# Router logits of a mixture-of-experts block from fp16 parts, with VectorE's work beside the first expert tiles laid out anew

**Profiler page.** The page is one execution under the profiler, slowest core; times in us unless marked ns, Lnnn a source line. Parts: engine busy times, 40 slices in busy tenths (PEclk is TensorE's granted clock), DMA queues, the critical chain, the costliest instruction groups (busy, mean ns, idle before and its releaser), DMA issues.

```text
span 1788.8 us, 44464 instructions
## 1 busy us (share of the span) xinstructions
PE 1657.4 (93%) x16182; PEld 1367.8 (76%) x16183; DVE 1327.1 (74%) x2636; ACT 832.5 (47%) x1634; POOL 704.6 (39%) x622
## 2 busy tenths in 40 slices
PE   3469997999999999789998999999999999999997
PEld 2447675666667667579997888899999999999886
DVE  2559997999999999779769877555555555555786
ACT  2135553555555555445543666444444444444442
POOL 1177766666676776533104774000000000000476
PEclk9779998999999999889999999999999999999998
DMA  7051020010000000032442765211111111111466
GB/s 216 23 137 54 21 69 20 23 67 22 21 21 39 20 20 20 20 122 85 158 137 85 265 228 172 72 53 47 47 48 52 47 47 47 47 47 53 137 203 178
DMA packets 101205, 142.53 MB, mean 80 GB/s; under 512 B 9720, under 2 KB 87880, under 8 KB 100680
## 3 DMA queue, kind: packets, MB, share of 16 engines
q1 hardware_dynamic: 92392, 118.87, 21.0%
q0 software_dynamic: 7872, 21.51, 3.7%
q10 hardware_dynamic: 832, 0.64, 0.1%
HBM read 87.62 MB, written 53.36 MB: 79 GB/s over the span
## 4 chain that ended last, share of the span: by engine, by line
PE 47%; DVE 4%; issue 2%; POOL 2%; DMA 1%; ACT 0%; POOLq 0%; DVEq 0%; SPq 0%; ACTq 0%
PE f_ps L1396 8%; PE f_ps L1397 7%; PE f_ps L1398 7%; PE f_y L1410 7%; PE f_y L1409 7%; PE f_y L1408 7%; POOL f_arena L1888 2%; PE f_t L1360 1%; DVE f_hl L1582 1%; PE f_logits L1367 1%; DVE f_hh L1580 1%; DMA out_dram<-f_arena 1%; PE f_pairs L1377 1%; DMA f_arena<-y_rows,slot 1%; DVE wr L1101 0%
## 5 line engine op out<-in xcount | busy, mean ns | idle before, releaser
L750 POOL TENSOR_TENSOR wr<-wr,head_of 128x1312 f16<-128x1312 f16 x130 | 305.7, 2371 | 125.7 <-DVE wr L817 118.8
L1489 ACT ACTIVATE f_hf<-f_ps,b1T_r,scale_r 128x256 f32<-128x256 f32 x384 | 196.1, 561 | 303.4 <-PE f_ps L1398 303.4
L1888 POOL DMA_INDIRECT f_arena<-y_rows,slot x82 | 85.6, 1044 | 600.5 <-DMA y_rows<-f_out 570.5
L1489 ACT ACTIVATE f_hf<-f_ps,b1T_s,scale_s 128x256 f32<-128x256 f32 (+1 forms) x336 | 169.1, 556 | 196.1 <-PE f_ps L1398 131.3
L1396 PE MATMUL f_ps<-f_xh,wr 128*128 128x256 f16 x768 | 209.3, 273 | 0.2 <-issue 0.2
L1408 PE MATMUL f_y<-wr,f_hh 128*128 x768 | 209.3, 273 | 0.0
L1398 PE MATMUL f_ps<-f_xh,wr 128*128 128x256 f16 x768 | 209.3, 273 | 0.0
L1410 PE MATMUL f_y<-wr,f_hl 128*128 x768 | 209.3, 273 | 0.0
L1409 PE MATMUL f_y<-wr,f_hh 128*128 x768 | 209.3, 273 | 0.0
L1397 PE MATMUL f_ps<-f_xl,wr 128*128 128x256 f16 x768 | 209.3, 273 | 0.0
L1396 PE MATMUL f_ps<-f_xh,w1s 128*128 128x256 f16 (+1 forms) x672 | 181.9, 273 | 7.1 <-DVE f_xl L1573 7.1
(11 more groups left out here) (287 smaller groups left out, 3788.8 us busy)
## 6 DMA issues: line engine op xcount, KB each, us to landing
f_arena<-in_L_ffn_W_r_dram SPq DMA_DIRECT2D x64, 512.0 KB, 5.0
slot_rows<-wr SPq DMA_DIRECT2D x16, 784.0 KB, 3.7
f_rows<-slot_rows SPq DMA_DIRECT2D x48, 256.0 KB
y_rows<-f_out SPq DMA_DIRECT2D x48, 256.0 KB, 2.2
wr<-in_L_ffn_W_s_dram SPq DMA_DIRECT2D x16, 512.0 KB, 4.5
wr<-in_txt_dram SPq DMA_DIRECT2D x2, 2048.0 KB, 14.1
part_rows<-f_out SPq DMA_DIRECT2D x15, 256.0 KB, 2.2
f_arena<-part_rows SPq DMA_DIRECT2D x15, 256.0 KB, 4.7
```

The source lines that it names most:

```text
L750: last = g.tensor_tensor(kbd[q][:, part], qk[q][:, 1, part].unsqueeze(1).to_broadcast([P, HG, SEQ]), head_of[:].unsqueeze(2).to_broadcast( ...
L1489: last = act.activation(hf[p % 2][:, j2, 0:cols], pair[p][:, j2, 0:cols], ACT.Gelu, bias=bias_of(2 * p + j2), scale=scale[:, 1:2])
L1888: g.indirect_dma_start(y[q][:, b], None, T["y"][:, :], bass.IndirectOffsetOnAxis(ap=T["slot"][:, which, t:t + 1], axis=0), bounds_check=NT ...
```

**Starting point.**

| what | before |
|---|---|
| median of 3 runs | 1788.96 us (1788.47 to 1790.64) |
| the profiled execution, its own time | 1790.51 us |
| its span in the trace | 1788.8 us |
| granted TensorE clock, mean over the span | 0.971 |
| TensorE matmul busy | 1657.4 us, 93% |
| VectorE busy | 1327.1 us, 74% |
| ScalarE busy | 832.5 us, 47% |
| GpSimd busy | 704.6 us, 39% |

**Computes.**

```python
def _layernorm(x, axis=-1, eps=1e-05):
    m = jnp.mean(x, axis=axis, keepdims=True)
    v = jnp.var(x, axis=axis, keepdims=True)
    return (x - m) / jnp.sqrt(v + eps)
...
        h_s = _experts_mlp(u, g_shared, W1_s, b1_s, W2_s, b2_s).sum(axis=-2)
        scores = jax.nn.sigmoid(u @ centroids)
        gpk, i_topk = jax.lax.top_k(scores, K)
        gk = gpk / scores.sum(axis=-1, keepdims=True)
        routed_all = _experts_mlp(u, g_routed, W1_r, b1_r, W2_r, b2_r)
        routed_topk = jnp.take_along_axis(routed_all, i_topk[..., None], axis=2)
        h_r = (gk[..., None] * routed_topk).sum(axis=-2)
        return u + h_s + h_r
...
    h = h + _L0_attn_ref(_layernorm(h, axis=-1), L0_attn_Wq, L0_attn_bq, L0_attn_Wk, L0_attn_bk, L0_attn_Wv, L0_attn_bv, L0_attn_Wo, L0_attn_bo)
    h = h + _L0_ffn_ref(_layernorm(h, axis=-1), L0_ffn_g_shared, L0_ffn_W1_s, L0_ffn_b1_s, L0_ffn_W2_s, L0_ffn_b2_s, L0_ffn_g_routed, L0_ffn_W1_r, L0_ffn_b1_r, L0_ffn_W2_r, L0_ffn_b2_r, L0_ffn_centroids)
```

**Modification.** The centroids are scaled by a power of two and kept as a high and a low fp16 part, which VectorE makes during attention. A pair's logits are three fp16 products for each half of the 256 features, instead of one fp32 product. The first six pairs (FLOW) take them from the tile's own fp16 parts `xh` and `xl`; the other fifteen are turned as before, copied as a high fp16 part by ScalarE, and given a low part by VectorE (`pair_low`), for which TensorE waits. The pairs are normed in the order of MADE; pairs 4 and 5 come later than before, and the statistics of the patch blocks go in three pieces instead of two. The scores, the choice, the counts and the starts come one unit earlier. In the first unit of each of the first tiles, VectorE adds the output of the tile before after its routing work and not ahead of it.

```diff
@@ -92,6 +92,7 @@
         self.cent = view["cent"].rearrange("p (k e) -> p k e", k=KD)
+        self.cent16 = view["cent16"].bitcast(F16).rearrange("p (n k e) -> p n k e", n=2, k=KD)
         self.b2s = view["b2s"].rearrange("p (s d) -> p s d", s=SHARED)
...
@@ -925,9 +926,12 @@
                     if live and isinstance(s, int) and s == FIND_AT:
+                        dve.wait_ge(S["second_in"], 32)
                         W.find_largest(dve)
...
                         W.find_scales(dve)
+                        link(dve.tensor_scalar(V.cent16[:, HI], V.cent, T["scale_s"][:, 5:6], None, ALU.mult))
+                        link(dve.scalar_tensor_tensor(V.cent16[:, LO], V.cent, T["scale_s"][:, 5:6], V.cent16[:, HI], ALU.mult, ALU.subtract))
                     if live and of_step(s, LOW_AT):
...
@@ -1055,6 +1059,8 @@
         dve.tensor_reduce(big[:, 1:2], top[:, KD * count:], AX, ALU.max)
+        other = self.b1[:] if self.router is None else self.router.rearrange("p k e -> p (k e)")
+        dve.tensor_reduce(big[:, 3:4], other, AX, ALU.max, apply_absolute_value=True)
         self.link(dve, dve.tensor_reduce(big[:, 2:3], self.b1[:], AX, ALU.max, apply_absolute_value=True))
...
@@ -1073,6 +1079,9 @@
         dve.tensor_scalar(scale[:, 3:4], big_all[:, 1:2], 2.0 ** 13, None, ALU.mult)
+        if self.router is not None:
+            dve.tensor_scalar(scale[:, 5:6], big_all[:, 3:4], 2.0 ** 13, None, ALU.mult)
+            dve.tensor_scalar(scale[:, 6:7], power[:, 3:4], 2.0 ** -13 / X_SCALE, None, ALU.mult)
         link(dve.scalar_tensor_tensor(scale[:, 4:5], power[:, 1:2], 2.0 ** -27, power[:, 2:3], ALU.mult, ALU.mult))
...
@@ -1131,8 +1140,14 @@
     FIRST_PAIR_OUT = DIRECT
-    SCORE_UNIT = (PAIRS + 1) // 2
-    COUNT_UNIT = 14
+    FLOW = 6
+    SCORE_UNIT = SHARED * (FLOW - 1)
+    COUNT_UNIT = SCORE_UNIT + 3
+    MADE = {0: (2, 3), 1: (6, 7), 2: (8, 9), 3: (10, 11), 4: (12, 13), 5: (14, 15, 4), 6: (16, 17), 7: (18, 19, 5), 8: (20,)}
+    FIRST_MADE = (0, 1)
+    ORDER = list(FIRST_MADE) + [k for m in sorted(MADE) for k in MADE[m]]
+    nth = lambda k: ORDER.index(k) + 1
+    assert sorted(ORDER) == list(range(PAIRS))
     blocks_of = lambda k: range(2 * k, min(2 * k + 2, TT))
...
@@ -1234,9 +1249,9 @@
                     if k >= EARLY:
-                        sp.wait_ge(S["xn_ready"], k + 1)
+                        sp.wait_ge(S["xn_ready"], nth(k))
                         sp.dma_start(as_blocks(T["xn"][rows_of, :]), xn[:, own]).then_inc(S["xn_stored"], 16)
-                    sp.wait_ge(S["base_ready"], k + 1)
+                    sp.wait_ge(S["base_ready"], nth(k))
                     sp.dma_start(as_blocks(T["base"][rows_of, :]), V.h2[:, own]).then_inc(S["base_stored"], 16)
...
@@ -1353,28 +1368,31 @@
                         pe.wait_ge(S["row_in"], 16 * (t - EARLY + 1))
                     else:
-                        pe.wait_ge(S["xn_ready"], t + 1)
+                        pe.wait_ge(S["xn_ready"], nth(t))
                     for k in range(KD):
                         for b in range(BLK):
...
                     mm.then_inc(S["x_turned"], 1)
 
-                def logits(k):
-                    pe.wait_ge(S["xT_ready"], k + 1)
+                def logits(k, high, low):
                     for n, t in enumerate(blocks_of(k)):
+                        own, rows_of = l_ps[:, t * EXPERTS:(t + 1) * EXPERTS], slice(n * P, (n + 1) * P)
                         for c in range(KD):
-                            mm = pe.matmul(l_ps[:, t * EXPERTS:(t + 1) * EXPERTS], xT[:, KD * n + c, :], V.cent[:, c, :], start=c == 0, stop=c == KD - 1)
+                            pe.matmul(own, high[:, c, rows_of], V.cent16[:, HI, c, :], start=c == 0, stop=False)
+                            pe.matmul(own, high[:, c, rows_of], V.cent16[:, LO, c, :], start=False, stop=False)
+                            mm = pe.matmul(own, low[:, c, rows_of], V.cent16[:, HI, c, :], start=False, stop=c == KD - 1)
                     mm.then_inc(S["logits_done"], 1)
 
-                def point(k):
-                    if 1 <= k <= PAIRS:
-                        logits(k - 1)
-                    if k < PAIRS:
-                        pe.wait_ge(S["xn_ready"], k + 1)
-                        for n, t in enumerate(blocks_of(k)):
+                def point(q):
+                    if 1 <= q <= PAIRS - FLOW:
+                        pe.wait_ge(S["pair_low"], q)
+                        logits(FLOW + q - 1, yh, yl)
+                    if 0 <= q < PAIRS - FLOW:
+                        pe.wait_ge(S["xn_ready"], nth(FLOW + q))
+                        for n, t in enumerate(blocks_of(FLOW + q)):
                             for c in range(KD):
-                                mm = pe.transpose(p_ps[:, (KD * n + c) * P:(KD * n + c + 1) * P], xn[:, t, c * P:(c + 1) * P], T["ident"][:])
+                                mm = pe.transpose(p_ps[:, c * TILE + n * P:c * TILE + (n + 1) * P], xn[:, t, c * P:(c + 1) * P], T["ident"][:])
                         mm.then_inc(S["pair_turned"], 1)
 
...
@@ -1427,8 +1445,10 @@
                     up(n, t, of_shared(u)[0], count_of(t) * P)
-                    if routing and n:
-                        point(2 * n - 1)
+                    if routing and u == 0 and t < FLOW:
+                        logits(t, xh, xl)
+                    if routing:
+                        point(2 * n - 4)
                     if routing and n == COUNT_UNIT:
...
@@ -1438,7 +1458,7 @@
                     if routing:
-                        point(2 * n)
+                        point(2 * n - 3)
 
...
@@ -1498,24 +1518,23 @@
 
-                def pair_copied(k):
-                    if 0 <= k < PAIRS:
-                        n = KD * len(blocks_of(k))
-                        act.wait_ge(S["pair_turned"], k + 1)
-                        act.activation(xT[:, 0:n, :].rearrange("p k c -> p (k c)"), p_ps[:, 0:n * P], ACT.Copy).then_inc(S["xT_ready"], 1)
+                def pair_high(q):
+                    if 0 <= q < PAIRS - FLOW:
+                        n = P * len(blocks_of(FLOW + q))
+                        act.wait_ge(S["pair_turned"], q + 1)
+                        act.activation(yh[:, :, 0:n], p_ps[:].rearrange("p (k c) -> p k c", k=KD)[:, :, 0:n], ACT.Copy, scale=X_SCALE).then_inc(S["pair_high"], 1)
 
                 def unbased(k):
-                    if k < PAIRS:
-                        act.wait_ge(S["xn_ready"], k + 1)
-                        for t in blocks_of(k):
-                            last = act.activation(V.h2[:, t, :], V.h2[:, t, :], ACT.Identity, bias=V.nma[:, t:t + 1], scale=V.opa[:, t:t + 1])
-                        last.then_inc(S["unbased"], 1)
+                    act.wait_ge(S["xn_ready"], nth(k))
+                    for t in blocks_of(k):
+                        last = act.activation(V.h2[:, t, :], V.h2[:, t, :], ACT.Identity, bias=V.nma[:, t:t + 1], scale=V.opa[:, t:t + 1])
+                    last.then_inc(S["unbased"], 1)
 
...
                         m = SHARED * t + u
-                        pair_copied(2 * m - 1)
-                        for k in (2 * m, 2 * m + 1):
+                        pair_high(2 * m - 4)
+                        for k in MADE.get(m - 1, ()) if m else FIRST_MADE:
                             unbased(k)
...
@@ -1524,7 +1543,7 @@
                             act.activation(cnt.rearrange("p t e -> p (t e)"), l_ps[:, 0:TT * EXPERTS], ACT.Copy).then_inc(S["counts_out"], 1)
-                        pair_copied(2 * m)
+                        pair_high(2 * m - 3)
                     return parts
...
@@ -1584,7 +1603,7 @@
                     dve.wait_ge(S["y_done"], t + 1)
-                    dve.wait_ge(S["base_ready"], t + 1)
+                    dve.wait_ge(S["base_ready"], nth(t))
                     if t:
...
@@ -1634,12 +1653,15 @@
                         hidden(n + u, u, T["scale_s"])
+                        first = isinstance(t, int) and t < SPLIT
                         if u == SHARED - 1:
                             split(t + 1)
-                        elif reached(t, 1):
+                        elif reached(t, 1) and not first:
                             finish_early(t - 1)
...
                             extra(u)
+                        if u == 0 and first and t:
+                            finish_early(t - 1)
 
...
@@ -1667,6 +1689,13 @@
                         last.then_inc(S["xn_ready"], 1)
+
+                def pair_low(q):
+                    if 0 <= q < PAIRS - FLOW:
+                        n = P * len(blocks_of(FLOW + q))
+                        dve.wait_ge(S["pair_high"], q + 1)
+                        dve.scalar_tensor_tensor(yl[:, :, 0:n], p_ps[:].rearrange("p (k c) -> p k c", k=KD)[:, :, 0:n], X_SCALE, yh[:, :, 0:n],
+                                                 ALU.mult, ALU.subtract).then_inc(S["pair_low"], 1)
 
...
@@ -1726,23 +1755,26 @@
                             dve.wait_ge(S["root_done"], 2)
```

(48 more changed lines are left out.)

**Estimate beforehand.** TensorE was taken to set the pace in the first eight expert tiles. 8.2 + 2.9 + 4.8 + 1.7 - 2.5 - 0.7 = 14.4 us saved, so 1774.6 us, range 1769 to 1782 us.

**After the run.** Faster: a run takes 0.55% less time than it did.

| | median | range | runs |
|---|---|---|---|
| before | 1788.71 us | 1788.47 to 1790.64 | 5 |
| changed | 1780.88 us | 1776.77 to 1782.17 | 5 |

The ratio is 0.9945, with a 95% interval of 0.9934 to 0.9956: 7.8 us faster, about half of the 14.4 us of the sum. The profiled execution took 1776.77 us, the fastest of the five, so the two spans (1774.9 and 1788.8 us) differ by more than the medians do. A second profile of the same kernel, taken with the experiments, has a span of 1781.8 us, and the stage is read from that one where the difference matters.

The account below looks back on a forecast made before the run.

Parts of the forecast that it names:

- Logits in fp16 save 0.40 us a pair, 8.2 us: TensorE, first eight expert tiles: twelve fp16 products at 0.39 us replace fp32 logits at 0.79 us, for 20.5 pairs.
- Six transpositions less, 2.9 us: TensorE, first eight expert tiles: six pairs need no transposition of their own, saving 0.49 us each.
- 4.8 us of waits and 1.7 us of clock go: TensorE's idle time at 944 to 956 and 968 to 980 us goes, and the 0.86 clock behind the long gap.
- 2.5 us of new waits: First eight expert tiles: 2.5 us added for new waits, as VectorE then needs about as long as TensorE.
- the three terms of the sum: Routing in the first expert tiles: 4.8 us of waits and 1.7 us of clock gone, 2.5 us of new waits added.
- VectorE needs about as long as TensorE: First eight expert tiles: fifteen low parts at 0.68 us add 10.2 us to VectorE, bringing it about level with TensorE.
- 0.7 us in attention: During attention: the scale and the parts of the centroids add 0.7 us.
- The strongest way to the other side, TensorE waiting for low parts that come late: First eight expert tiles: low parts late by 2 us at eight of fifteen pairs give 1793 us; slower had chance 0.03.

**Why the prediction had the direction right and the size too large.**

The forecast was 1775 us, with 1769 to 1782 us as its range; the change took the kernel from 1788.71 to 1780.88 us, 7.8 us where the sum said 14.4 us.

**The main cause of the outcome.** The change took 12.9 us of work from TensorE, but VectorE's list became as long as TensorE's: busy 104.6 of 106.2 us over four tiles, where it had been busy 90.2 of 107.0 us. So most of what TensorE was spared came back as waiting for VectorE and as the lower clock behind the waits: between two kernels that both have the new order of the addition (below), the saving of 12.9 us was worth 3.1 us. Taking about 1.6 us of other work a unit from VectorE (a shorter search for the largest weights), with nothing of the change altered, brought 8.3 us more (1774.53 us); narrowing GpSimd's additions, which hold VectorE's instructions up, brought 6.5 us (1776.32 us).

More than half of the measured gain came from the other part of the change, the addition of each tile's output moved behind VectorE's routing work. Put alone into the kernel before, it gave 4.6 us (1785.96 instead of 1790.52 us). With it alone undone, the changed kernel took 1789.44 instead of 1782.86 us, and could not be told from the kernel before (ratio 0.9992, 0.9982 to 1.0002): TensorE's waits in this stage were then 15.5 us, against 6.9 us in the kernel before, and the lower clock behind them cost about 1.9 us more, together 10.5 us of the 12.9 us taken off. So the fp16 logits and all the rest of the change were worth 3.1 us with the new order (1785.96 against 1782.86 us), barely clear of noise, and 1.1 us, not clear of noise, without it. Whether the two parts help each other is not shown: 4.6 and 1.1 us make 5.7 us against the 7.7 us of both, a difference within the intervals.

Step by step:

- *Logits in fp16 save 0.40 us a pair, 8.2 us.* Right in kind, too small: the twelve products take 0.30 us and not 0.39 us, so 0.49 us a pair and 10.0 us. The price had been taken from short products of another stage, which are spaced at 0.033 us; these follow at 0.025 us. The Trainium skill, "TensorE: Matmul & The Clock Gate", section "Wait — 56ns, not 53.3ns?", gives about 25 ns from start to start as the least for small products; the trace agrees. Where VectorE doesn't hold TensorE back the saving shows in full: a tile had four pairs' logits at 0.79 us and has five at 0.30 us, 1.7 us less, and its stretch fell from 26.5 to 24.8 us.
- *Six transpositions less, 2.9 us.* Right: they are gone, and those that stay take the same 0.49 us.
- *4.8 us of waits and 1.7 us of clock go.* This step failed. The 4.1 us wait before the ninth tile did go, and so did a 0.8 us one. But TensorE then waited 2.2 us, a little earlier, for the output's addition itself, which now stood behind the gates (the weights of the chosen experts) and a search of 2.35 us in VectorE's queue. In a second profile of the changed kernel, taken beside the experiments, the clock fell behind that wait as it had behind the old one (0.93 over 25.4 us, 1.8 us). The change moved that hole and made it smaller: 27.4 to 25.4 us for this tile. The order alone, in the kernel before, did close most of it: the wait shrank from 4.1 to 1.2 us, the clock was 1.00, and the tile took 22.7 us. There the gates are in the second unit of their tile, behind the low part for the next one. The change has moved the choice one unit earlier, and with it the gates into a first unit, ahead of the addition. No run moved that alone.
- *2.5 us of new waits.* Too small, and this is the other half of the miss. In that second profile the waits at 768 to 985 us were 4.4 us for the next tile's low part, 2.5 us for the pairs' low part and 2.2 us for the addition, 9.1 us, where the kernel before had 6.9 us. The clock cost 28.4 x 0.06 = 1.7 us in the second tile and 1.8 us in the ninth, against 27.4 x 0.06 = 1.6 us before. Waits and clock together went from 8.5 to 12.6 us, 4.1 us more, where the three terms of the sum said 4.0 us less. With 12.9 us of work removed that makes 8.8 us; the stage was 8.3 us shorter.
- *VectorE needs about as long as TensorE.* The reading was right, but it was priced as a few small waits. It counted the fifteen low parts (9.9 us in the trace, 10.2 us forecast) and left out what VectorE loses to GpSimd. The norms now fall beside GpSimd's bias additions more often: their mean went from 544 to 718 ns, 6.8 us over 39 of them. It is the addition's new place that moved them there: with the addition ahead again, in the changed kernel, their mean was 543 ns, and with it behind, in the kernel before, 636 ns. With GpSimd's additions cut to 8 of 256 columns the mean was 416 ns and the kernel took 1776.32 us, 6.5 us less; the second tile fell from 28.4 to 24.9 us, its wait from 3.0 to 1.0 us.
- *0.7 us in attention.* Not to be seen: the first tile was turned at 767.9 us before, at 766.2 and 767.8 us in the two profiles of the changed kernel, and the other profiles lie between 765.9 and 769.3 us.
- *The strongest way to the other side, TensorE waiting for low parts that come late.* It did happen, with 2.5 us and not 16 us; with the output's addition ahead of the routing work it was 6.2 us. Without making those low parts the kernel took 1779.86 instead of 1782.86 us, with intervals that overlap; the two tiles that held the waits fell from 26.8 and 26.2 us to 24.8 us.

The order pays by less standing still (VectorE waited 15.0 us for outputs with the addition ahead, 3.3 us with it behind) and loses part of that to GpSimd, as the norms' means of 543 and 718 ns show. What stays open is how large each side is in kernel time, as no run moved one without the other, and how much of the 8.3 us of the shorter search the kernel before would have gained too.

**What to carry to other kernels.**

When two engines are near level, a cut on one is worth only what the other has to spare. Add the new work to the second engine's list for the same stretch, at the durations that its instructions have there, and compare the sums: 104.6 of 106.2 us busy says that the next microsecond has to come from VectorE. In an in-order queue, an instruction that waits for a late product belongs behind the work that is ready, but not behind so much that its own reader comes to wait for it. A hole that a sum takes as closed should be followed by the question of what ends last there once it is closed.

**What the runs showed of the hardware.**

- Beside a 128x512 addition on GpSimd (1.27 us in the median, up to 1.72 us), a VectorE instruction takes 1.0 us longer: 1.75 for 0.75 us, 1.48 for 0.48 us. With the additions narrowed to 8 columns a block, the same instructions took 0.75 and 0.48 us. The Trainium skill, "SBUF — State Buffer", section "SBUF: two separate sides", says that the two engines share one pair of ports as an exclusive lock and not as a share of bandwidth: of a GpSimd instruction and a VectorE one that is in a 2-port perf mode or has two SBUF inputs, the one that starts first has the pair for the whole instruction, and the other is blocked. The additions agree with it. One row does not look like it: beside GpSimd's power of 24 columns, 4.21 us long, four norms took 1.38 us, and the four of another unit that met no addition took 1.37 us. The measurement decides, so this long GpSimd instruction on few columns did not hold VectorE up.
- The same wait of TensorE, 2.2 us, was followed by a clock of 0.93 over its tile in one execution and of 1.00 in another: 25.4 and 23.8 us for the same work. The granted clock is at its lower level of 1.2 GHz for a while in the one, and at 2.4 GHz throughout in the other. So a hole of this size costs its own length, and in some executions nearly as much again (here 1.6 us). Of the four profiles that have this wait of 2.2 us, three show 0.93. Tiles with a wait of 3.0 to 5.0 us had a clock of 0.94 in every profile that has one, and the two with a wait of 1.0 and 1.2 us had 1.00.
- fp16 products of 8 columns, each with weights of its own, follow each other at 0.025 us, where fp32 ones took 0.79 us for 8 records, 0.10 us each.
